# GpSimd's addition of the feed-forward output, made one step later in the program

## The chip, the cores and the metric

The kernel runs on one core of a Trainium2 chip. The metric is the device time of one execution in microseconds (us); the median of three runs is given. The program is written engine by engine: TensorE (PE in the profile), VectorE (DVE), ScalarE (ACT), GpSimd (POOL) and SyncE (SP, which issues the transfers) each have an instruction stream of their own, in the order in which it is written, and wait for each other by semaphores only.

## The reference

One adaptive-layernorm block on x of 8 batches x 512 tokens x 256 channels, in float32. The inputs c and wmod give six rows per batch (shift, scale and gate for each half; the gates are kept at least 0.25 away from zero). Cut to what matters:

```python
h = layernorm(x) * (1 + ca) + sa
q, k, v, a, g = split(h @ w_in.T, 5)               # 16 heads of 16 channels
q = q * rsqrt(mean(q * q per head) + eps)
u = tanh(k) * v;  a = clip(sigmoid(a + 2), 0.6, 0.9995)
memory = scan over tokens, in chunks of 64: decay a, input u
y = sigmoid(g) * (q * memory) + (1 - sigmoid(g)) * v
x = x + ga * (y @ w_out.T)                         # first residual
h = layernorm(x) * (1 + cb) + sb
hid = silu(h @ gate.T) * (h @ up.T)                # 1024 hidden channels, ternary weights
x = x + gb * (rmsnorm(hid) @ proj.T)               # second residual
```

## The kernel before

All of x stays on the chip in `x_all` (128 partitions x 8 batches x 4 token tiles x 256). The eight batches go through a software pipeline. A step (b, f) with f = b - 1 does the attention half of batch b, the feed-forward half of batch f up to its hidden values, and the end of batch f - 1, on all engines at once. Steps (0) and (1) and the step (2, 1) are written out, b = 3 to 6 run as a loop (`Fori`), and step (7, 6) is written out again with `last=True`, followed by a tail for batch 7. So the loop body runs four times.

VectorE in a step (`step`, L1064): the layernorm statistics of batch b + 1 (`first_ln`: four BN_STATS L795, four BN_AGGR L802, and `var_eps` = variance + eps, L807; not in the last step), `first_residual(f)` (L909, adds the attention output, which lies in PSUM, to x), the statistics of the second layernorm of f (L795, L802, L807 again), the decay's clamp and prefix scan of b (L832, L834, L837), `scale_ffn(f - 1)` (L955: four instructions that write the scaled feed-forward output of batch f - 1 into `ffn_g`), then k times v (`key_value`, L843), the low halves of h2 (`low_parts`, L826 on `ffn_in`), the memory scans (L852), the eight hidden tiles (`ffn_tiles`: L920 and L927), `query_scale` and `combine` (L885, L893, L896), the sums of squares (L951) and at the end the low halves of h1 of batch b + 1 (L826 on `h_lo`), each of which counts up `h1_ok`.

ScalarE meanwhile moves the ten projection tiles of b out of PSUM (`evacuate`, L544 to L555), normalises batch f (`normalise2`, L628, after GpSimd's `shift2`), makes h2 and its high half (L521, L523), and does silu and rounding for the hidden tiles (L594, L600). TensorE runs `project(b, f)` (L1286; the transposition of h2's source stands ahead of its tile 6), `gate_up` (L1352; its first group waits for h2's low halves, its second for the last query tile to have left PSUM), the sums for the query norm, `down` (L1379), and `output_projection(b)` (L1335, waits for `combine`).

GpSimd in a step (`step`, L421): `inverse_std_shift(b + 1)` (three small instructions, after `var_eps`), `second_shift(f)` (three, after the second statistics), `hidden_rs(f - 1)`, `second_residual(f - 1)` (L419: one addition of 128 x 1024 numbers, x_all plus `ffn_g`, in place; it waits for `scale_ffn(f - 1)` by `f_scaled`, and its end, `out_ok`, lets SyncE store the batch), and `query_norm(b)` (a Newton iteration of thirteen instructions on 128 x 64). There is one buffer `ffn_g`; `scale_ffn` of the next batch waits for `hidden_rs`, which stands behind the addition on GpSimd.

Of the kernel before, what the change touches and what calls it, by code (L numbers as in the profile page):

```python
# [6 lines left out]
def adaln_attention_ffn_kernel(nc, x, w_in, w_out, w_gate_up, w_proj, c, wmod, gate_rows, out):  # L7
# [16 lines left out]
    NC = D // P  # L24
# [21 lines left out]
    with ctx:  # L46
# [3 lines left out]
        def sem(name):  # L50
            return ctx.enter_context(nc.semaphore(name))
# [168 lines left out]
        h1_act, h1_ok, h2_act, h2_ok = sem("h1_act"), sem("h1_ok"), sem("h2_act"), sem("h2_ok")  # L220
# [83 lines left out]
        def x_of(b):  # L304

            if isinstance(b, int):
                return x_all[:, b]
            return x_all[:, bass.ds(b, 1)].rearrange("p b n m -> p (b n) m")
# [13 lines left out]
        def peeled(f):  # L322

            return isinstance(f, int) and f == 1
# [14 lines left out]
        def _(pool):  # L339
# [29 lines left out]
            def inverse_std(k, b, tiles=slice(0, NT)):  # L369

                pool.wait_ge(ln_stats[k], b + 1)
                pool.tensor_tensor(rstd[:, k, tiles], var_eps[:, k, tiles], half_neg[:, tiles],  # L372
                                   ALU.pow).then_inc(ln_rstd[k], 1)

            def inverse_std_shift(b):

                n = shifts(b)

                pool.wait_ge(ln_stats[0], b + 1)
                pool.tensor_tensor(mean_neg[:, :], meanvar[:, 0, :, 0], minus_one[:, :], ALU.mult).then_inc(ln_neg, 1)  # L380
                inverse_std(0, b)
                pool.wait_ge(ln_neg, n)
                pool.wait_ge(ln_rstd[0], b + 1)
                pool.tensor_tensor(shift[:, :], mean_neg[:, :], rstd[:, 0], ALU.mult).then_inc(ln_shift, 1)

            def second_shift(f):

                pool.wait_ge(ln_agg[1], f + 1)
                pool.tensor_tensor(mean_neg2[:, :], meanvar[:, 1, :, 0], minus_one[:, :], ALU.mult).then_inc(ln2_neg, 1)
                inverse_std(1, f)  # L390
                pool.wait_ge(ln2_neg, f)
                pool.wait_ge(ln_rstd[1], f + 1)
                pool.tensor_tensor(shift2[:, :], mean_neg2[:, :], rstd[:, 1], ALU.mult).then_inc(ln2_shift, 1)

            def query_norm(b):

                pool.wait_ge(seed_ok, b + 1)
                n0 = b * 3 * STEPS
                pool.tensor_tensor(q_rs[:, :].bitcast(i32), seed[:, :], seed_add[:, :].to_broadcast([P, QN]), ALU.add).then_inc(newton, 1)  # L399
                for k in range(3):  # L400
                    at = n0 + 1 + k * STEPS
                    pool.wait_ge(newton, at)
                    pool.tensor_tensor(nt_a[:, :], q_rs[:, :], q_rs[:, :], ALU.mult).then_inc(newton, 1)
                    pool.wait_ge(newton, at + 1)
                    pool.tensor_tensor(nt_b[:, :], nt_a[:, :], q_nms[:, :], ALU.mult).then_inc(newton, 1)
                    pool.wait_ge(newton, at + 2)
                    pool.tensor_tensor(nt_a[:, :], nt_b[:, :], newton_add[:, :].to_broadcast([P, QN]), ALU.add).then_inc(newton, 1)
                    pool.wait_ge(newton, at + 3)
                    pool.tensor_tensor(q_rs[:, :], q_rs[:, :], nt_a[:, :], ALU.mult).then_inc(
                        newton if k < 2 else qrs_ok, 1)  # L410

            def hidden_rs(f):
                pool.wait_ge(hms_ok, f + 1)
                pool.tensor_tensor(hid_rs[:, :], hid_ms[:, :], half_neg[:, :], ALU.pow).then_inc(hrs_ok, 1)

            def second_residual(f):
                pool.wait_ge(f_scaled, 4 * f + 4)
                xs = x_of(f)
                pool.tensor_tensor(xs, xs, ffn_g[:, :, :], ALU.add).then_inc(out_ok, 1)  # L419

            def step(b, f, last=False):  # L421

                if not last:
                    inverse_std_shift(b + 1)
                second_shift(f)
                if not peeled(f):
                    hidden_rs(f - 1)
                second_residual(f - 1)
                query_norm(b)
                if last:  # L430
                    for n in range(2):
                        inverse_std(1, b + n, slice(2 * n, 2 * n + 2))
                    hidden_rs(f)
# [24 lines left out]
            inverse_std_shift(2)  # L458
            hidden_rs(0)
            step(2, 1)  # L460
            with pool.Fori(3, B - 1) as i:
                step(i, i - 1)
            step(B - 1, B - 2, last=True)
            second_residual(B - 2)
            hidden_rs(B - 1)
# [1182 lines left out]
```

## Time and profile before

| what | value |
|---|---|
| runs | 420.0, 420.06, 420.88 us; median 420.06 |
| profiled execution | 417.99 us, its span 416.3 us |
| busy share of the span | PE 92%, DVE 88%, ACT 69%, POOL 29% |
| granted TensorE clock, mean | 0.992 |
| chain that ended last | PE 50%, DVE 18%, ACT 13%, issue 13%, POOL 4% |
| L419, seven times | 2.36 us each, at 135.9 to 391.5 |
| L843, sixteen times | 665 ns at the least, 680 ns median, 2485 ns at the most |

The span runs from the first to the last instruction that the profiler recorded; the time is that of the same execution with what lies around it. In the chain, followed back from the last instruction, "issue" is time for which the profile shows nothing that was waited for. The start of a loop step is 44.6 us behind the start of the one ahead of it.

### The profile page before, as it was taken

The page shows a single profiled execution, that of the slowest core. Times are in us where ns is not written, and L with a number is a line of the kernel's source. Part 1 is how long each engine was busy: PE and PEld are TensorE (multiplying, and loading weights), DVE is VectorE, ACT ScalarE, POOL GpSimd, SP SyncE. Part 2 cuts the span into 40 slices and gives each one's busy share as a digit, 9 for nine tenths or more (in the row PEclk, how much of TensorE's full clock was granted, in tenths as well). Part 3 has the DMA queues.
Part 4 walks back from the last instruction along what each step waited for, and adds up shares of the span by engine and source line. Part 5 has one row for each costly group of instructions (what it writes and reads, how often), then busy time and mean ns, then how long its engine had stood idle before and what let it go on. Part 6 is the DMA issues. An engine that isn't in the chain of part 4 may idle for free.

```text
span 416.3 us, 6884 instructions
## 1 busy us (share of the span) xinstructions
PE 382.7 (92%) x2257; PEld 235.8 (57%) x2257; DVE 364.8 (88%) x746; ACT 286.7 (69%) x512; POOL 121.4 (29%) x192
## 2 busy tenths in 40 slices
PE   4788799896999999899989999899989999999995
PEld 4435445633747577455845495357645675557554
DVE  5599997897997798989999989989898999897886
ACT  3479884868484695779568883978577959760491
POOL 3050740080210621515042603251152305251300
PEclk9899999989999999999999999999999999999999
DMA  7992020000000100010001000100010000000011
GB/s 265 395 348 104 1 104 0 2 1 2 0 0 2 54 0 2 0 50 2 2 0 50 0 0 0 50 0 0 0 42 9 0 0 18 33 2 2 16 36 50
DMA packets 13589, 17.07 MB, mean 41 GB/s; under 512 B 488, under 2 KB 12288, under 8 KB 13312
## 3 DMA queue, kind: packets, MB, share of 16 engines
q1 hardware_dynamic: 13568, 16.80, 11.6%
q8 instruction: 12, 0.20, 0.2%
q14 instruction: 9, 0.07, 0.1%
HBM read 12.59 MB, written 4.21 MB: 40 GB/s over the span
## 4 chain that ended last, share of the span: by engine, by line
PE 50%; DVE 18%; ACT 13%; issue 13%; POOL 4%; DMA 1%; DVEq 1%; ACTq 0%; POOLq 0%; SPq 0%
PE ring L1352 21%; PE rows L1379 9%; PE ring L1286 6%; DVE stats L795 4%; PE ring L1335 3%; PE rows L1315 2%; PE turn L1266 2%; POOL rstd L372 2%; PE ring L1359 2%; ACT ffn_in L628 2%; ACT kv L548 2%; ACT h_hi L523 1%; PE turn L1325 1%; DVE h_lo L826 1%; DVE meanvar L802 1%
## 5 line engine op out<-in xcount | busy, mean ns | idle before, releaser
L1352 PE MATMUL ring<-ffn_in,wguT 128*128 128x512 f16 x512 | 116.2, 383 | 6.1 <-DVE ffn_in L826 2.9
L1352 PEld LDWEIGHTS ring<-ffn_in,wguT 128*128 128x128 bf16 x512 | 49.5, 99 | 68.4 <-DVE ffn_in L826 5.5
L1286 PE MATMUL ring<-h_hi,win_hi 128*128 128x512 f16 x160 | 60.7, 379 | 1.4 <-ACT hidden_all L484 1.4
L1286 PE MATMUL ring<-h_hi,win_lo 128*128 128x512 f16 x160 | 60.6, 379 | 0.0
L1286 PE MATMUL ring<-h_lo,win_hi 128*128 128x512 f16 x160 | 60.6, 379 | 0.0
L594 ACT ACTIVATE wraw<-ring,now_f 128x512 f32<-128x512 f32 x64 | 44.2, 691 | 23.4 <-PE ring L1352 22.9
L1379 PE MATMUL rows<-wprojT,hidden_all 128*128 128x256 bf16 x480 | 55.2, 273 | 0.5 <-ACT wprojT L516 0.3
L920 DVE SCALAR_TENSOR_TENSOR wraw<-ring,now_f,wraw 128x512 f32<-128x512 f32 x64 | 47.5, 742 | 6.8 <-PE ring L1352 4.0
L1379 PEld LDWEIGHTS rows<-wprojT,hidden_all 128*128 128x128 f16 x480 | 46.7, 98 | 6.8 <-DVE hidden_all L927 0.8
L927 DVE TENSOR_TENSOR hidden_all<-wraw,hidden_all 128x512 f16<-128x512 f32 x64 | 45.5, 713 | 1.2 <-ACT hidden_all L600 1.1
L600 ACT ACTIVATE hidden_all<-wraw 128x512 f16<-128x512 f32 x64 | 39.8, 622 | 1.0 <-DVE wraw L920 0.9
L951 DVE TENSOR_TENSOR wraw<-wraw 128x512 f32<-128x512 f32 x42 | 26.9, 685 | 4.9 <-ACT wraw L606 4.6
L1335 PE MATMUL ring<-wout_ga,query 128*128 128x256 f32 x128 | 29.4, 382 | 1.1 <-issue 1.1
L544 ACT ACTIVATE decay<-ring,one_col,now_p 128x512 f32<-128x512 f32 x16 | 12.3, 768 | 23.2 <-PE ring L1286 23.2
L1286 PEld LDWEIGHTS ring<-h_hi,win_hi 128*128 128x128 f16 x160 | 16.0, 100 | 20.8 <-DVE h_lo L826 2.9
L399 POOL TENSOR_TENSOR q_rs<-seed,seed_add 128x64 int32<-128x64 int32 x8 | 5.8, 728 | 72.4 <-DVE seed L862 72.4
L606 ACT ACTIVATE wraw<-wraw 128x512 f32<-128x512 f32 x48 | 26.5, 619 | 0.0
L1335 PEld LDWEIGHTS ring<-wout_ga,query 128*128 128x128 f32 x128 | 23.5, 190 | 5.3 <-issue 1.9
L419 POOL TENSOR_TENSOR x_all<-x_all,ffn_g 128x1024 f32 (+1 forms) x7 | 16.5, 2356 | 34.0 <-DVE ffn_g L955 34.0
L1286 PEld LDWEIGHTS ring<-h_hi,win_lo 128*128 128x128 f16 x160 | 15.6, 98 | 18.9
L372 POOL TENSOR_TENSOR rstd<-var_eps,half_neg 128x4 f32<-128x4 f32 (+1 forms) x17 | 17.6, 1035 | 25.9 <-DVE var_eps L807 25.9
L1286 PEld LDWEIGHTS ring<-h_lo,win_hi 128*128 128x128 f16 x160 | 15.6, 98 | 15.7
(222 smaller groups left out, 717.3 us busy)
## 6 DMA issues: line engine op xcount, KB each, us to landing
x_all<-in_L_attn_x_dram SPq DMA_DIRECT2D x8, 512.0 KB, 9.8
out_dram<-x_all SPq DMA_DIRECT2D x7, 512.0 KB, 2.9
wraw<-in_L_ffn_w_gate_up_dram SPq DMA_DIRECT2D x1, 2048.0 KB, 13.5
gates<-gate_rows_dram SPq DMA_DIRECT2D x2, 1024.0 KB, 4.5
ffn_in<-in_L_wmod_dram SPq DMA_DIRECT2D x3, 512.0 KB, 7.9
wraw<-in_L_ffn_w_proj_dram SPq DMA_DIRECT2D x1, 1024.0 KB, 9.1
recur<-in_L_attn_w_in_dram SPq DMA_DIRECT2D x1, 768.0 KB, 5.5
recur<-in_L_attn_w_in_dram SPq DMA_DIRECT2D x2, 256.0 KB, 6.1
```

Source lines behind the costliest of these rows:

```text
L372: pool.tensor_tensor(rstd[:, k, tiles], var_eps[:, k, tiles], half_neg[:, tiles], ALU.pow).then_inc(ln_rstd[k], 1)
L594: act.activation(silu_g[:, m % 2], ring[2 * ((m + 1) % 2)][:, :], ACT.Silu, scale=now_f[:, 2 * NC:2 * NC + 1]).then_inc(silu_ok, 1)
L600: act.activation(hid_hl[:, m, :, 0], hid[:, m].rearrange("p (t c) -> p t c", c=P), ACT.Copy).then_inc(hi_ok, 1)
L606: act.activation(hid[:, m], hid[:, m], ACT.Square).then_inc(sq_ok, 1)
L795: dve.bn_stats(stats[:, k, t], x_of(b)[:, t]).then_inc(ln_own[k], 1)
L920: dve.scalar_tensor_tensor(hid[:, m], ring[2 * ((m + 1) % 2) + 1][:, :], now_f[:, 2 * NC + 1:2 * NC + 2], silu_g[:, m % 2], ALU.mult, ALU. ...
L927: dve.tensor_tensor(hid_hl[:, m, :, 1], hid[:, m].rearrange("p (t c) -> p t c", c=P), hid_hl[:, m, :, 0], ALU.subtract).then_inc(lo_ok, 1)
L951: dve.tensor_tensor(hid[:, dst], hid[:, dst], hid[:, src], ALU.add).then_inc(acc_ok, 1)
L1286: mm = pe.matmul(ring[n % 4][:, :], w, r[:, h, :], start=(k == 0), stop=(k == 5))
L1335: mm = pe.matmul(ring[2 + t // 2][:, (t % 2) * D:(t % 2 + 1) * D], q_t[:, h, t * P:(t + 1) * P], wout_ga[:, h, :], start=(h == 0), stop=(h ...
L1352: mm = pe.matmul(ring[2 * ((m + 1) % 2) + which][:, :], wguT[:, h, at:at + P], r[:, h, :], start=(k == 0), stop=(k == 3))
L1379: mm = pe.matmul(dst, hid_hl[:, m, t, part], wprojT[:, m, :], start=(m == 0 and part == 0), stop=(m == NH - 1 and part == 1))
```

## The change

`second_residual` leaves its place between `hidden_rs` and `query_norm` and goes to the front of the next step, behind a wait for that step's h1 low halves. The batch numbers shift: step (b, f) now adds batch f - 2. The step (2, 1) adds nothing. Since one addition more is then due in the last step, that step adds batch 4 at its front and batch 5 behind `query_norm`; batch 6 is added where it was.

```diff
             def step(b, f, last=False):
 
+                if not peeled(f):
+                    pool.wait_ge(h1_ok, b * NC + NC)
+                    second_residual(f - 2)
                 if not last:
                     inverse_std_shift(b + 1)
                 second_shift(f)
                 if not peeled(f):
                     hidden_rs(f - 1)
-                second_residual(f - 1)
                 query_norm(b)
+                if last:
+                    second_residual(f - 1)
                 if last:
                     for n in range(2):
                         inverse_std(1, b + n, slice(2 * n, 2 * n + 2))
```

The instruction streams of the other four engines are the same as before. On GpSimd, the loop body before (lines are those of the kernel before; `ISA` and `REGISTER_ALU` rows are waits and register arithmetic):

```order
L380 TENSOR_TENSOR mean_neg<-meanvar,minus_one 128x4
L372 TENSOR_TENSOR rstd<-var_eps,half_neg 128x4
L382 REGISTER_ALU
L384 TENSOR_TENSOR shift<-mean_neg,rstd 128x4
L389 TENSOR_TENSOR mean_neg<-meanvar,minus_one 128x4
L372 TENSOR_TENSOR rstd<-var_eps,half_neg 128x4
L391 REGISTER_ALU
L393 TENSOR_TENSOR shift<-mean_neg,rstd 128x4
L414 TENSOR_TENSOR hid_rs<-hid_ms,half_neg 128x4
L417 ISA
L419 ISA
L419 TENSOR_TENSOR x_all<-x_all,ffn_g 128x1024
```

and the same loop body now, from its first instruction on:

```order
L417 ISA
L419 ISA
L419 TENSOR_TENSOR x_all<-x_all,ffn_g 128x1024
L379 REGISTER_ALU
L380 TENSOR_TENSOR mean_neg<-meanvar,minus_one 128x4
L372 TENSOR_TENSOR rstd<-var_eps,half_neg 128x4
L382 REGISTER_ALU
L384 TENSOR_TENSOR shift<-mean_neg,rstd 128x4
L389 TENSOR_TENSOR mean_neg<-meanvar,minus_one 128x4
L372 TENSOR_TENSOR rstd<-var_eps,half_neg 128x4
L391 REGISTER_ALU
L393 TENSOR_TENSOR shift<-mean_neg,rstd 128x4
```

The addition went from behind the last of the small instructions to ahead of the first of them.

On GpSimd, from the end of the last step's query norm to the end of its program, before:

```order
L407 TENSOR_TENSOR nt_a<-nt_b,newton_add 128x64
L409 TENSOR_TENSOR q_rs<-q_rs,nt_a 128x64
L372 TENSOR_TENSOR rstd<-var_eps,half_neg 128x2 x2
L414 TENSOR_TENSOR hid_rs<-hid_ms,half_neg 128x4
L419 TENSOR_TENSOR x_all<-x_all,ffn_g 128x1024
L414 TENSOR_TENSOR hid_rs<-hid_ms,half_neg 128x4
```

and now:

```order
L407 TENSOR_TENSOR nt_a<-nt_b,newton_add 128x64
L409 TENSOR_TENSOR q_rs<-q_rs,nt_a 128x64
L419 TENSOR_TENSOR x_all<-x_all,ffn_g 128x1024
L372 TENSOR_TENSOR rstd<-var_eps,half_neg 128x2 x2
L414 TENSOR_TENSOR hid_rs<-hid_ms,half_neg 128x4
L419 TENSOR_TENSOR x_all<-x_all,ffn_g 128x1024
L414 TENSOR_TENSOR hid_rs<-hid_ms,half_neg 128x4
```

One addition has come in directly behind the query norm of batch 7.

## Rows read from the trace of the kernel before

**Rows 1.** Chain of waits, a loop step: start us, us, what.

```profile
252.19 1.31 DVE stats L795 x4
254.78 0.68 DVE x_all L909
...
257.61 1.17 POOL rstd L372
...
268.14 0.69 DVE ffn_in L826
268.87 3.19 PE ring L1352 x14
```

**Rows 2.** Timeline, GpSimd and VectorE: start us, us, engine, line, what, count [idle before].

```profile
261.08 1.64 DVE L955 SCALAR_TENSOR_TENSOR ffn_g<-rows,hid_rs,gates 128x256 f32<-128x256 f32 x4
...
262.90 2.36 POOL L419 TENSOR_TENSOR x_all<-x_all,ffn_g 128x1024 f32 x1 [2.35 <-DVE ffn_g L955]
263.32 3.09 DVE L843 TENSOR_TENSOR kv<-kv,v_t 128x512 f32<-128x512 f32 x2 [0.61 <-ACT v_t L550]
...
33.30 1.29 DVE L843 TENSOR_TENSOR kv<-kv,v_t 128x512 f32<-128x512 f32 x2 [0.35 <-ACT v_t L550]
```

**Rows 3.** Timeline, ScalarE and TensorE around the first gate_up groups, same step.

```profile
259.49 2.07 ACT L628 ACTIVATE ffn_in<-x_all,shift,rstd 128x256 f32 x4 [2.91 <-POOL shift L393]
...
266.31 0.81 ACT L523 ACTIVATE ffn_in<-turn,now_f 128x512 f16<-128x512 f32 x1
...
267.79 0.59 PE L1352 MATMUL ring<-ffn_in,wguT 128*128 128x512 f16 x2
...
269.26 0.76 ACT L555 ACTIVATE query<-ring,now_p 128x512 f32<-128x512 f32 x1
...
270.06 1.51 PEld L1352 LDWEIGHTS ring<-ffn_in,wguT 128*128 128x128 bf16 x8 [0.22 <-ACT query L555]
```

**Rows 4.** Timeline, VectorE at the start of the same step.

```profile
250.90 1.28 DVE L826 TENSOR_TENSOR h_lo<-h,h_hi 128x512 f16<-128x512 f32 x2
252.11 1.40 DVE L795 BATCH_NORM_STATS2 stats<-x_all 128x6 f32 x4
...
253.95 0.17 DVE L807 TENSOR_SCALAR var_eps<-meanvar 128x4 f32<-128x4 f32 x1
```

**Rows 5.** Timeline, three places where VectorE and GpSimd run side by side.

```profile
89.87 1.39 DVE L795 BATCH_NORM_STATS2 stats<-x_all 128x6 f32<-128x256 f32 x4
90.57 0.29 POOL L407 TENSOR_TENSOR nt_a<-nt_b,newton_add 128x64 f32<-128x64 f32 x1
...
56.31 0.74 POOL L448 TENSOR_TENSOR ffn_g<-ffn_g 8x256 f32<-8x256 f32 x1
56.49 0.58 DVE L757 TENSOR_SCALAR unpow<-pow 128x8 int32<-128x8 int32 x1
...
135.86 2.36 POOL L419 TENSOR_TENSOR x_all<-x_all,ffn_g 128x1024 f32<-128x1024 f32 x1 [18.58 <-DVE ffn_g L955]
136.70 0.75 DVE L920 SCALAR_TENSOR_TENSOR wraw<-ring,now_f,wraw 128x512 f32<-128x512 f32 x1 [0.92 <-PE ring L1352]
137.37 1.40 DVE L870 SCALAR_TENSOR_TENSOR recur<-gate,recur 128x512 f32<-128x512 f32 x1
```

**Rows 6.** Timeline, last step: end of the query norm, VectorE behind it, output projection.

```profile
369.33 0.81 POOL L409 TENSOR_TENSOR q_rs<-q_rs,nt_a 128x64 f32<-128x64 f32 x1
...
370.55 0.68 DVE L927 TENSOR_TENSOR hidden_all<-wraw,hidden_all 128x512 f16<-128x512 f32 x1
371.85 0.75 DVE L920 SCALAR_TENSOR_TENSOR wraw<-ring,now_f,wraw 128x512 f32<-128x512 f32 x1 [0.62 <-ACT wraw L594]
372.52 1.28 DVE L885 TENSOR_TENSOR query<-turn,query 128x512 f32<-128x512 f32 x2
...
374.91 1.28 DVE L896 TENSOR_TENSOR query<-query,recur 128x512 f32<-128x512 f32 x2
375.70 3.84 PE L1335 MATMUL ring<-wout_ga,query 128*128 128x256 f32 x16 [0.69 <-issue]
```

## The prediction

> **What bounds the kernel now.** I read the chain of waits first, in order of time, over one loop step (b = 5). It shows what a step hangs on: VectorE's statistics of the next batch, the first residual, the second statistics, GpSimd's root for them, ScalarE's normalisation, and at the end VectorE's second low half of h2, after which TensorE goes on [rows 1]. So VectorE stands in the chain twice: at the step's start, and just ahead of the first `gate_up` group. The start of the step is the place to which the addition moves.
>
> Next the timeline where the addition ran. It starts at 262.90, and the two multiplications k times v, which start beside it, take 3.09 us, where the same two elsewhere take 1.29 [rows 2]. VectorE is held by 3.09 - 1.29 = 1.80 us, until 263.32 + 1.80 = 265.12, that is 0.14 before the addition's recorded end at 265.26. The same stall can be seen elsewhere, and what is spared it too [rows 5]. An instruction with both inputs in SBUF (L870) is held, until about 0.12 before the addition's end. One with an input in PSUM (L920) beside the same addition is not. Four BN_STATS, one SBUF input each, take 1.39 us beside GpSimd's Newton steps, against 1.40 without [rows 4]. And, third, a TENSOR_SCALAR from SBUF to SBUF of only 8 columns takes 0.58 us beside a GpSimd instruction that ends at 57.05; `var_eps`, a TENSOR_SCALAR of 4 columns, takes 0.17 with GpSimd idle [rows 4, 5]. It was held too, until 57.07 - 0.17 = 56.90.
>
> **The change, part by part.** No instruction is added or taken away on any engine but a wait. Seven additions of 2.36 us stay; five move to the start of the following step, one to behind the last query norm, the last stays.
>
> *What the old place gives back.* VectorE gets its 1.80 us, but h2's low half cannot start before ScalarE's high half, which ends at 266.31 + 0.81 = 267.12 [rows 3]. So the second low half comes at about 267.85 in place of 268.83 [rows 1]. TensorE, which did two matmuls of the group from 267.79 (0.59 for both, the second 0.22 behind the first), could do the third at 268.22 and not at 268.87 [rows 1, 3]: 0.65 us earlier. Then the second group: its weights load only at 270.06, released by ScalarE's last query tile, which ends at 269.26 + 0.76 = 270.02 [rows 3]. Before, six matmuls from 268.87 also led to 270.17 (two take 0.59 and fourteen 3.19, so they start 0.217 apart) [rows 1, 3]. So the 0.65 us are handed to another wait at once. ScalarE has been without a pause since 259.49, and that start hangs on GpSimd's `shift2` [rows 3]. I take 0; at most 0.1 per step, the difference between 270.06 and 270.17. In the step (2, 1) nothing is gained either: only L870 was held there, by about 0.7 us, off the chain.
>
> *What the new place costs in the loop.* The addition waits for the second h1 low half, which ends at 250.90 + 1.28 = 252.18 [rows 4]. From release to start it took 0.18 us before (L955 ends at 262.72, start at 262.90) [rows 2]; with one more wait ahead of it I take 0.22. It then runs from 252.40 to 254.76. BN_STATS beside it are free by their row; the first residual has one input in PSUM and is free by L920's. Between them stands `var_eps` at 253.95 [rows 4], of the kind that was held. It gets through at 254.76 - 0.14 = 254.62, so 0.67 us late; from 0.63 with a start 0.18 after release to 0.81 with 0.36. The nearest row is the 8-column one, so I take the whole of it; the lower end is 0, if 4 columns slip through. Behind it on VectorE wait the first residual, the second statistics and, by them, GpSimd's root and ScalarE's start at 259.49, all in the chain [rows 1, 3]. From there on TensorE, ScalarE and VectorE pass the delay on; its only slack, TensorE's wait ahead of the transposition, waits for the same ScalarE. Four steps: 4 x 0.67 = 2.7 us, between 0 and 3.2.
>
> The Trainium skill, "SBUF — State Buffer", section "Who interferes with whom", speaks against this place: `tensor_scalar` from SBUF to SBUF may use both ports, and whichever engine comes first holds the pair for its whole instruction. To the letter `var_eps` would wait for the recorded end, 0.81 us, and the loop cost 3.2; the rows have the release 0.14 earlier, hence 2.7.
>
> GpSimd's own work is covered: `inverse_std_shift(b + 1)` is needed only in the hidden tiles, and takes some 1.5 us in the pause before the second statistics. SyncE's stores come a step later, the last two where there is time left: at nothing. In the last step there is no `first_ln`; the addition of batch 4 runs beside the first residual and four BN_STATS and ends before the `var_eps` there. Nothing.
>
> *What the last step costs.* The addition of batch 5 starts when the query norm ends, 369.33 + 0.81 = 370.14 [rows 6], and lets go at 370.14 + 2.36 - 0.14 = 372.36. At 370.55 VectorE issues L927, both inputs in SBUF: held for 1.81 us. Before, VectorE had paused 0.62 us ahead of L920, and this is absorbed. L927 takes 0.61 to the next, L920 0.67: L885 starts at 373.64 and not at 372.52, 1.12 later. `combine` (L896) and the output projection at 375.70, which waits for it, follow [rows 6], and the whole tail hangs on that. So 1.1 us; between 0 (the low half comes first and GpSimd waits) and 1.8 (the whole hold).
>
> *Sum.* 2.7 + 1.1 - 0 = 3.8 us. The profiled execution would go from 417.99 to 421.8. It lies 2.07 us below the median of the runs; against the median the forecast is 420.06 + 3.8 = **423.9 us**.
>
> **The rivals.**
> 1. *VectorE's relief reaches TensorE* (faster). Place: between the second and third matmul of `gate_up`. Price: 4 x 0.65 = 2.6 us back, less 1.1 in the last step: 418.6. For it: TensorE does stand there, released by VectorE [rows 1]. Against it: the load at 270.06 waits for ScalarE [rows 3], and `var_eps` must slip through. It decides if ScalarE's last query tile would be out by 269.5, where the relieved first group ends. Chance 0.08.
> 2. *Only the last step pays.* `var_eps` is too small to be held: +1.1, less up to 0.4 from the second group: 420.8 to 421.2. Against it stands the 8-column row [rows 5]. Chance 0.10.
> 3. *Only the loop pays*: L927 in the last step takes the port first, or TensorE absorbs it: 422.8. Chance 0.08.
> 4. *All statistics are held.* Then the second BN_STATS, at about 252.45, waits until 254.62: 2.2 us, four times, and 1.1: 430.0. Against it: the four BN_STATS that were not held [rows 5]. Chance 0.03.
> 5. *Nothing to be measured*: the delay finds slack that I do not see, or the addition's wait falls otherwise than the order of instructions tells. 420.1, chance 0.05.
>
> **How the numbers follow.** The forecast keeps 0.66. Its own range is 422.5 to 425.1 (the upper end 3.2 + 1.8). Taking in rivals 2 and 3, the range is 420.8 to 425.1; left out are rivals 1, 4 and 5, together 0.16. About 0.2%, 0.84 us, is what a measurement of this kernel can tell from no change. Faster by more than that: rival 1, 0.08. Within it: rival 5, and a part of rival 2, 0.08. Slower: 0.84.
>
> **What would show it.** In the timeline of the changed kernel: the addition 0.2 us behind the second h1 low half; `var_eps` there with 0.8 us in place of 0.17, in four steps; the k times v pair at 1.3 us; TensorE no longer waiting for VectorE's low half in `gate_up` but for ScalarE's query; loop steps 45.3 us long in place of 44.6; in the last step L927 with 2.5 us, and the output projection about 1.1 us later against its step. I am wrong if `var_eps` stays at 0.17 us, or if loop steps get no longer in spite of it.

## The result, and the profile after

The changed kernel takes 422.64 us (median of 19 runs, 419.6 to 425.73), the kernel before in the same sessions 419.61 (416.62 to 422.45). The ratio is 1.0069, with a 95% interval from 1.0042 to 1.0095: slower by 0.7%, some 2.9 us. The ratios here and below leave out the few executions in a slower state and compare all the others, so they are not the quotient of the two medians. The forecast was 3.8 us more, with a range that holds the time; the loop's term was too large.

The timeline of the changed kernel at the start of the loop step b = 5, VectorE and GpSimd at first, later ScalarE and TensorE around the first `gate_up` groups (columns: start us, us, engine, line, what, count, idle before and who ended it; lines behind the change are four higher than before):

```profile
253.44 1.29 DVE L830 TENSOR_TENSOR h_lo<-h,h_hi 128x512 f16<-128x512 f32 x2
254.64 1.40 DVE L799 BATCH_NORM_STATS2 stats<-x_all 128x6 f32 x4
255.01 2.35 POOL L419 TENSOR_TENSOR x_all<-x_all,ffn_g 128x1024 f32 x1 [14.36 <-DVE h_lo L830]
256.49 0.90 DVE L811 TENSOR_SCALAR var_eps<-meanvar 128x4 f32<-128x4 f32 x1
257.31 1.27 DVE L913 TENSOR_TENSOR x_all<-x_all,ring 128x512 f32 x2
...
262.61 2.07 ACT L632 ACTIVATE ffn_in<-x_all,shift,rstd 128x256 f32 x4 [3.48 <-POOL shift L393]
...
266.43 1.29 DVE L847 TENSOR_TENSOR kv<-kv,v_t 128x512 f32<-128x512 f32 x2 [0.61 <-ACT v_t L554]
...
270.90 1.89 PE L1356 MATMUL ring<-ffn_in,wguT 128*128 128x512 f16 x8
...
273.18 1.41 PEld L1356 LDWEIGHTS ring<-ffn_in,wguT 128*128 128x128 bf16 x8 [0.88 <-ACT query L559]
273.19 1.90 PE L1356 MATMUL ring<-ffn_in,wguT 128*128 128x512 f16 x8 [0.39 <-ACT query L559]
```

Four things are to be seen, against [rows 2 to 4]. The addition starts 0.28 us after the second low half of h1 (253.44 + 1.29 = 254.73). `var_eps` takes 0.90 us in place of 0.17: held for 0.73, until 256.49 + 0.90 - 0.17 = 257.22, that is 0.14 before the addition's recorded end at 257.36. The four BN_STATS beside the addition take 1.40, as ever, and the two halves of the first residual 1.27. And k times v is free: 1.29 in place of 3.09. Behind the first `gate_up` group next to nothing is left of that: that group now runs through without a gap (eight matmuls in 1.89), and TensorE then stands for ScalarE's last query tile, 0.39 us on the matmul side.

The steps' starts, from VectorE's timeline of the changed kernel (the first line belongs to the written-out step (2, 1), the second to the first loop step; the last is the first residual, with which the last step begins):

```profile
111.73 1.40 DVE L799 BATCH_NORM_STATS2 stats<-x_all 128x6 f32<-128x256 f32 x4
...
164.55 1.40 DVE L799 BATCH_NORM_STATS2 stats<-x_all 128x6 f32 x4
...
299.70 1.40 DVE L799 BATCH_NORM_STATS2 stats<-x_all 128x6 f32 x4
...
344.75 1.28 DVE L913 TENSOR_TENSOR x_all<-x_all,ring 128x512 f32<-128x512 f32 x2
```

and those of the kernel before (the line at 254.18 is the first residual of step b = 5):

```profile
110.15 1.39 DVE L795 BATCH_NORM_STATS2 stats<-x_all 128x6 f32<-128x256 f32 x4
...
162.97 1.40 DVE L795 BATCH_NORM_STATS2 stats<-x_all 128x6 f32 x4
...
254.18 1.28 DVE L909 TENSOR_TENSOR x_all<-x_all,ring 128x512 f32 x2
...
296.68 1.40 DVE L795 BATCH_NORM_STATS2 stats<-x_all 128x6 f32 x4
...
341.24 1.28 DVE L909 TENSOR_TENSOR x_all<-x_all,ring 128x512 f32<-128x512 f32 x2
```

A loop step is 45.05 us long ((299.70 - 164.55) / 3), and was 44.57: 0.48 more, 1.92 for four. Step (2, 1) is 52.82 us long in both. In the last step, the timeline of the changed kernel shows this:

```profile
373.62 2.36 POOL L419 TENSOR_TENSOR x_all<-x_all,ffn_g 128x1024 f32<-128x1024 f32 x1
374.06 2.46 DVE L931 TENSOR_TENSOR hidden_all<-wraw,hidden_all 128x512 f16<-128x512 f32 x1
...
377.11 1.27 DVE L889 TENSOR_TENSOR query<-turn,query 128x512 f32<-128x512 f32 x2
...
380.29 3.85 PE L1339 MATMUL ring<-wout_ga,query 128*128 128x256 f32 x16 [0.91 <-issue]
```

The low half of a hidden tile beside the addition (L931, L927 before) takes 2.46 us in place of 0.68 [rows 6]. From the step's first residual to the query scale it is 377.11 - 344.75 = 32.36 us, before 372.52 - 341.24 = 31.28: 1.08 more. The output projection follows by the same amount.

The two profiled spans differ by 4.6 us (416.3 and 420.9). 1.92 + 1.08 = 3.00 of it lie in the steps, 1.58 ahead of the first loop step (162.97 and 164.55). All of that is there when step (2, 1) begins (110.15 and 111.73), the first step in which the two kernels differ. TensorE's granted clock was lower ahead of it, by the stretches of the first 100 us (before, then changed; columns: busy us and count of PE, PEld, DVE, ACT, POOL, granted clock, DMA share, GB/s):

```profile
0.00:100.00 100.00, 82.43 (x448) 47.35 (x449) 82.24 (x202) 69.15 (x123) 33.08 (x64) 0.97 0.36 127
```

```profile
0.00:100.00 100.00, 83.99 (x437) 47.97 (x441) 80.68 (x200) 67.59 (x120) 32.76 (x64) 0.93 0.37 127
```

So the 1.58 us are no effect of the change, and the second experiment shows such a difference again. The 3.00 us of the steps are the 2.9 of the runs. Runs with the same mean granted clock say the same: at 0.996 the changed kernel took 419.6 us twice, and the kernel before, in the sessions of the experiments, 416.53 to 416.77 us in eight runs, so 2.8 to 3.1 less.

### The profile page after: what moved, and what is told of

The parts are those of the page before. It is cut to its first block, busy times and chain, and to the rows that moved or that the text cites. A ratio compares the mean times of both kernels' runs of the same rounds, so it can differ in the third digit from the quotient of the medians.

```text
span 420.9 us, 6884 instructions
## 1 busy us (share of the span) xinstructions
PE 386.5 (92%) x2252; PEld 237.4 (56%) x2257; DVE 361.2 (86%) x746; ACT 286.7 (68%) x512; POOL 121.1 (29%) x192
## 4 chain that ended last, share of the span: by engine, by line
PE 51%; ACT 19%; DVE 13%; issue 10%; POOL 3%; DMA 1%; DVEq 1%; ACTq 0%; POOLq 0%; SPq 0%
PE ring L1356 17%; PE rows L1383 9%; PE ring L1290 8%; DVE stats L799 4%; PE rows L1319 3%; PE ring L1339 3%; PE turn L1270 2%; POOL rstd L372 2%; ACT query L559 2%; PE ring L1363 2%; ACT ffn_in L525 2%; ACT ffn_in L527 2%; ACT ffn_in L632 2%; ACT gate L556 1%; DVE x_all L913 1%
## 5 line engine op out<-in xcount | busy, mean ns | idle before, releaser
L931 DVE TENSOR_TENSOR hidden_all<-wraw,hidden_all 128x512 f16<-128x512 f32 x64 | 47.3, 740 | 1.2 <-ACT hidden_all L604 1.1
```

Source lines behind the costliest of these rows:

```text
L931: dve.tensor_tensor(hid_hl[:, m, :, 1], hid[:, m].rearrange("p (t c) -> p t c", c=P), hid_hl[:, m, :, 0], ALU.subtract).then_inc(lo_ok, 1)
```

## The experiments

The theory: two holds, `var_eps` in four loop steps and a low half in the last one, make the whole loss. Step lengths are read from the profiles, from one row of BN_STATS to the next as above; they resolve a few hundredths, while a ratio has an interval of 0.3 to 0.4% to each side.

**1. Batch 5 added in the last step where it stood before.**

```diff
                     hidden_rs(f - 1)
-                query_norm(b)
                 if last:
                     second_residual(f - 1)
+                query_norm(b)
```

> The changed kernel, with batch 5 added in the last step where it stood before (ahead of the query norm). Theory H (two holds: var_eps in four loop steps, L927's successor in the last step): loop steps stay at 45.05 us, the last step gets its 1.08 us back; so about +1.9 us against the kernel before (ratio 1.0045). Rival S (the loss is not in the steps, but in the first 160 us, which were 1.6 us longer in the changed kernel's profile): nothing changes, +3.0 (1.007). Rival W (the new place as such costs, by its wait or by the company of statistics and first residual): as H here.

Measured: 422.04 us against 418.23, ratio 1.0077 (1.0043 to 1.0111). VectorE's timeline:

```profile
166.06 1.40 DVE L799 BATCH_NORM_STATS2 stats<-x_all 128x6 f32 x4
...
301.21 1.40 DVE L799 BATCH_NORM_STATS2 stats<-x_all 128x6 f32 x4
346.26 1.28 DVE L913 TENSOR_TENSOR x_all<-x_all,ring 128x512 f32<-128x512 f32 x2
355.28 3.07 DVE L847 TENSOR_TENSOR kv<-kv,v_t 128x512 f32<-128x512 f32 x2 [0.52 <-ACT v_t L554]
377.54 1.28 DVE L889 TENSOR_TENSOR query<-turn,query 128x512 f32<-128x512 f32 x2
```

The loop steps stay at 45.05, (301.21 - 166.06) / 3. The last step is back at 377.54 - 346.26 = 31.28, although k times v is held there again (3.07): in the last step that hold is off the chain, the one behind the query norm is on it. The ratio's interval holds the 1.0045 of the theory, and also the 1.007 of rival S; the rows decide. In this execution the first loop step begins at 166.06, 3.09 later than in the kernel before; that too is there already at the start of step (2, 1) (113.24 and 110.15).

**2. The kernel before, with only batch 5's addition behind the last query norm.**

```diff
-                second_residual(f - 1)
+                if not last:
+                    second_residual(f - 1)
                 query_norm(b)
                 if last:
+                    second_residual(f - 1)
                     for n in range(2):
```

> The kernel before, with only batch 5's addition moved behind the last query norm. H: loop steps 44.57 us as before, the pair of query-scale instructions of the last step 1.1 us later after its first residual, the output projection too; +1.1 us (ratio 1.0026). S: no change or +1.6, without a difference in the last step. A rival in which TensorE absorbs the hold: 0.

Measured: 421.49 us against 418.23, ratio 1.0042 (1.0008 to 1.0076). VectorE's timeline:

```profile
165.69 1.40 DVE L797 BATCH_NORM_STATS2 stats<-x_all 128x6 f32 x4
...
299.41 1.40 DVE L797 BATCH_NORM_STATS2 stats<-x_all 128x6 f32 x4
343.98 1.28 DVE L911 TENSOR_TENSOR x_all<-x_all,ring 128x512 f32<-128x512 f32 x2
373.29 2.47 DVE L929 TENSOR_TENSOR hidden_all<-wraw,hidden_all 128x512 f16<-128x512 f32 x1
376.34 1.27 DVE L887 TENSOR_TENSOR query<-turn,query 128x512 f32<-128x512 f32 x2
```

Loop steps of 44.57, a last step of 376.34 - 343.98 = 32.36: the tail's 1.08 us alone. Up to the last step every engine's instructions are those of the kernel before, and yet the first loop step begins at 165.69 and not at 162.97, with a clock of 0.91 in the first 100 us. So that much comes and goes with the execution, and rival S falls.

**3. `var_eps` of the next batch behind the first residual.** `add_eps` is the last instruction of `ln_combine`, which writes `var_eps`, with its wait, made a function of its own.

```diff
             def step(b, f, last=False):
                 if not last:
-                    first_ln(b + 1)
+                    for t in range(NT):
+                        ln_tile(0, b + 1, t)
+                    ln_combine(0, b + 1, eps=False)
                 first_residual(f)
+                if not last:
+                    add_eps(0, b + 1)
                 second_ln(f)
```

> The changed kernel, with var_eps of the next batch behind the first residual in place of ahead of it, so that it is issued after the addition has ended; the addition still stands beside the statistics and the first residual. H: var_eps 0.17 us, no delay, and 0.1 us of the old wait is saved: loop steps 44.47 us; the last step still pays 1.08; in all +0.7 (ratio 1.0017). W: loop steps stay at 45.05, +3.0 (1.007).

Measured: 418.31 us against 418.23, ratio 0.9982 (0.9951 to 1.0013). VectorE and GpSimd:

```profile
255.73 1.40 DVE L799 BATCH_NORM_STATS2 stats<-x_all 128x6 f32 x4
256.10 2.37 POOL L419 TENSOR_TENSOR x_all<-x_all,ffn_g 128x1024 f32 x1 [14.35 <-DVE h_lo L834]
257.46 1.25 DVE L917 TENSOR_TENSOR x_all<-x_all,ring 128x512 f32 x2
258.63 0.16 DVE L815 TENSOR_SCALAR var_eps<-meanvar 128x4 f32<-128x4 f32 x1
...
299.83 1.40 DVE L799 BATCH_NORM_STATS2 stats<-x_all 128x6 f32 x4
```

The addition still runs beside the statistics and the first residual, and nothing is held. So it was neither the place nor the wait, but this one instruction. The step is 44.10 us long, not the 44.47 expected: with `var_eps` out of the way the first residual starts 1.73 us after the statistics, and not 2.07 as before (254.18 - 252.11). The instruction and its wait had been 0.34 us of the chain, which I had not counted. So the expected 0.7 us more was wrong: four times 0.47 less in the loop, 0.21 less in step (2, 1), where `var_eps` moves too, and 1.08 more in the last step make 1.0 us less.

**4. Half an addition in the loop.** The addition at the front of the loop steps takes only two of the four token tiles; the feed-forward output of the other two is left out for batches 0 to 3.

```diff
-                    second_residual(f - 2)
+                    second_residual(f - 2, NT if last else 2)
```

> The changed kernel, with the addition at the front of the loop steps cut to two of the four token tiles (the feed-forward output of the other two is left out for batches 0 to 3). H: the addition takes some 1.2 us and ends before var_eps is issued, which stays at 0.17 us; loop steps 44.47 us, in all +0.7 (ratio 1.0017). W (what costs is the addition's company or its wait, whatever its length): loop steps about 45, or, where it goes by length, 44.8.

Measured: 420.07 us against 418.23, ratio 1.0037 (1.0000 to 1.0075). VectorE and GpSimd:

```profile
252.14 1.40 DVE L799 BATCH_NORM_STATS2 stats<-x_all 128x6 f32 x4
252.51 1.27 POOL L419 TENSOR_TENSOR x_all<-x_all,ffn_g 128x512 f32 x1 [14.36 <-DVE h_lo L830]
253.99 0.17 DVE L811 TENSOR_SCALAR var_eps<-meanvar 128x4 f32<-128x4 f32 x1
...
296.62 1.40 DVE L799 BATCH_NORM_STATS2 stats<-x_all 128x6 f32 x4
```

An addition that ends at 253.78, ahead of `var_eps`, costs nothing. The step is 44.48 us: with both holds gone, the old and the new, the loop gains 0.09 us a step. That is all that the old hold had been worth. With the last step's 1.08 it makes the expected 0.7 us more.

**5. Both repairs**: experiments 1 and 3 together.

> The changed kernel with both repairs: var_eps of the next batch behind the first residual, and batch 5 added where it stood before. H: loop steps as in the run with var_eps late, 44.10 us, the last step 31.28 from its first residual to the query scale; 4 x -0.47 = -1.9 us against the kernel before (ratio 0.9955). If a third cost of the addition's new place is still hidden, it comes out slower than that: about 1.000.

Measured: 417.06 us against 420.18, ratio 0.9909 (0.9868 to 0.9950). VectorE's timeline:

```profile
164.33 1.40 DVE L799 BATCH_NORM_STATS2 stats<-x_all 128x6 f32 x4
...
296.57 1.40 DVE L799 BATCH_NORM_STATS2 stats<-x_all 128x6 f32 x4
...
340.65 1.28 DVE L917 TENSOR_TENSOR x_all<-x_all,ring 128x512 f32<-128x512 f32 x2
...
371.93 1.28 DVE L893 TENSOR_TENSOR query<-turn,query 128x512 f32<-128x512 f32 x2
```

Loop steps of 44.08 us, a last step of 31.28; by the loop steps 4 x 0.49 = 1.96 us less, and 0.23 less in step (2, 1), where `var_eps` moves too (52.59 us in place of 52.82). That is 2.2 us, at the near end of the ratio's interval (2.1 us); the medians say 3.1. At a mean granted clock of 0.995 two runs took 414.4 and 414.66, against 416.53 and 416.67 at 0.996 in the kernel before: 1.9 to 2.3 less. No third cost shows.

**6. The order of the chain turned round.** If the step hangs on the way from the first residual to ScalarE's normalisation, the statistics of the next batch should not stand ahead of it. With the tail of experiment 1, on VectorE and GpSimd:

```diff
             def step(b, f, last=False):
-                if not last:
-                    first_ln(b + 1)
                 first_residual(f)
                 second_ln(f)
+                if not last:
+                    first_ln(b + 1)
...
-                if not last:
-                    inverse_std_shift(b + 1)
                 second_shift(f)
                 if not peeled(f):
                     hidden_rs(f - 1)
+                if not last:
+                    inverse_std_shift(b + 1)
```

> The changed kernel with batch 5 added where it stood before, and VectorE's first_ln(b + 1) moved from ahead of the first residual to behind the second statistics (GpSimd's inverse_std_shift(b + 1) accordingly behind hidden_rs). The addition then stands beside the first residual and the second statistics, and var_eps of those comes about 3.2 us into the step, after it has ended. H, if the chain from first residual to ScalarE's normalisation bounds the step: ScalarE's normalisation starts about 2 us earlier and a loop step is 1.5 to 2 us shorter, 42.6 to 43.1 us; in all -6 to -8 us (ratio 0.981 to 0.986). If TensorE or VectorE is the bound, 44 us or more, ratio above 0.993.

Measured: 408.55 us against 420.18, ratio **0.9737** (0.9700 to 0.9775): the fastest of all. The timeline:

```profile
245.60 1.28 DVE L913 TENSOR_TENSOR x_all<-x_all,ring 128x512 f32 x2
245.97 2.36 POOL L419 TENSOR_TENSOR x_all<-x_all,ffn_g 128x1024 f32 x1 [14.36 <-DVE h_lo L830]
248.78 0.17 DVE L811 TENSOR_SCALAR var_eps<-meanvar 128x4 f32<-128x4 f32 x1
250.51 2.07 ACT L632 ACTIVATE ffn_in<-x_all,shift,rstd 128x256 f32 x4 [0.43 <-POOL shift L393]
256.06 1.28 DVE L847 TENSOR_TENSOR kv<-kv,v_t 128x512 f32<-128x512 f32 x2
259.78 3.62 PE L1356 MATMUL ring<-ffn_in,wguT 128*128 128x512 f16 x16
...
288.01 1.27 DVE L913 TENSOR_TENSOR x_all<-x_all,ring 128x512 f32 x2
```

The addition now ends at 248.33, ahead of the second statistics' `var_eps`, which is free. ScalarE's wait for `shift2` shrinks from 2.91 us [rows 3] to 0.43, the first two `gate_up` groups run without a gap (sixteen matmuls in 3.62), and a step is 42.41 us long, 2.16 less than before and a little less than the 42.6 that I had named as the least. Between 160 and 340 us the profile shows TensorE busy for all of the 180 us, where it was 172.81 before: its own work now fills the loop. Four loop steps make 8.6 us; the written-out step (2, 1), which has the same swap, gives 0.8 (52.04 us in place of 52.82). So the rows account for 9.4 of the ratio's 11 us. Two runs at a mean granted clock of 0.995 (407.13 and 407.18) are 9.4 to 9.6 us below the eight at 0.996 of the kernel before; no row shows the rest.

**7. The same swap in the kernel before**, with every addition in its old place.

> The same swap in the kernel before, with every addition in its old place. H: the swap gains here too, but k times v is now held by the addition where VectorE has less slack: 43 to 44.2 us a loop step, in all -1.5 to -6 us (ratio 0.986 to 0.996), slower than the swap with the addition in its new place. If the hold at the old place never matters, the two swaps are equal.

Measured: 418.38 us against 420.18, ratio 0.9938 (0.9897 to 0.9979). The timeline:

```profile
253.56 1.28 DVE L909 TENSOR_TENSOR x_all<-x_all,ring 128x512 f32 x2
...
264.01 3.45 DVE L843 TENSOR_TENSOR kv<-kv,v_t 128x512 f32<-128x512 f32 x2
264.28 2.62 POOL L419 TENSOR_TENSOR x_all<-x_all,ffn_g 128x1024 f32 x1 [3.52 <-DVE ffn_g L955]
...
269.92 3.20 PE L1352 MATMUL ring<-ffn_in,wguT 128*128 128x512 f16 x14 [1.12 <-DVE ffn_in L826]
...
297.73 1.28 DVE L909 TENSOR_TENSOR x_all<-x_all,ring 128x512 f32 x2
```

A step takes 44.17 us. Here k times v comes right behind `scale_ffn`, the addition falls upon it, and TensorE stands 1.12 us within the first `gate_up` group for VectorE's low half. So once ScalarE is early, the hold at the old place does bound the step: with the swap, the addition's new place is worth 44.17 - 42.41 = 1.76 us a step in the two profiled executions, most of the 2.17 by which k times v is held here (3.45 against 1.28). In the kernel as it was, it is worth 0.1. One thing stays open: the rows give 2.4 us less than before (4 x 0.40 and 0.8 in step (2, 1)), which fits the ratio, but two runs at a mean granted clock of 0.996 took 412.8 us, 3.7 to 4.0 less than the kernel before at that clock. There the new place would be worth some 1.4 us a step; no trace shows such a run.

## Why the prediction was right, and where its size was off

- *The old place gives back nothing.* Right. The 0.65 us at `gate_up` went to the wait for ScalarE's query, as forecast (0.88 us on the load side). I took 0 and named 0.1 as the most; it was 0.1: the second group's load came 18.54 us into the step in place of 270.06 - 252.11 = 17.95 [rows 3, 4], 0.59 later, its first matmul only 0.49 (273.19 - 254.64 against 270.17 - 252.11).
- *`var_eps` is held by the addition, and by nothing else.* Right, shown by experiments 3 and 4. The hold was 0.73 us where I had 0.67; the addition started 0.28 us after its release, not 0.22.
- *Four times 0.67, 2.7 us.* This is the term that was mis-sized: 1.92. The step that failed is "from there on TensorE, ScalarE and VectorE pass the delay on", with the whole hold put in for the delay. Of the 0.73 us the first residual felt 0.59: it starts 0.82 us after `var_eps` is issued (257.31 - 256.49) and started 0.23 after it before. By the chain of waits the sequencer's steps for the first residual (its waits and register arithmetic) lie between the two: at 254.07 before, behind `var_eps`, and at 256.62 to 256.89 now, inside the hold. That they make up the 0.14 is read from these rows; no run takes them away. ScalarE's normalisation was 0.59 later too (7.97 us into the step, before 259.49 - 252.11 = 7.38). The 0.1 us above comes off that: 0.48. The forecast of 423.9 us lies 1.3 us above the time: 0.8 by this term, nearly all else by the kernel before, whose median was 420.06 ahead of the prediction and 419.61 beside the result.
- *The last step, 1.1.* Right: 1.08, by experiments 1 and 2, with L927's hold of 1.78 and the pause of 0.62 that takes up a part of it.
- *Rivals.* 1 (the relief reaches TensorE) is true only in another kernel, that of experiments 6 and 7. 2 and 3 fall by the rows, each naming only a part of the loss. 4 falls by the 1.40 us of BN_STATS. 5 falls by the interval.
- The Trainium skill, "SBUF — State Buffer", section "Who interferes with whom", says that `tensor_scalar` can take the pair of ports that VectorE shares with GpSimd, and that the first to issue keeps it for its whole instruction. The trace agrees down to four columns (0.90 us against 0.17), but the release was 0.14 us ahead of the recorded end. In experiment 7 VectorE's k times v, with two inputs in SBUF, came first (264.01 against 264.28), and GpSimd's addition took longer (2.62 us against 2.36).

## What to carry to other kernels

Moving a GpSimd instruction away from VectorE work that it held up paid here only where that work ended a wait: in the loop as it was, another wait stood 0.1 us behind it, and the gain came only when the chain ahead of that was cut. At the new place every VectorE instruction has to be looked at, the smallest too: one of 4 columns between two groups that were not held gave all of the loop's loss, 1.92 of 3.00 us, because it stood in the chain. When a step hangs on a chain, look first for work at its head that nobody needs soon: here four statistics, made at 252.11 in the kernel before, which ScalarE uses only when it normalises the next batch, from 277.50 on.

## What the runs showed of the hardware that was not expected

Half of the addition's columns take 1.27 us against 2.36. The same instruction stream reached the first loop step at 162.97 us in one execution and at 165.69 in another, with a granted clock of 0.97 and 0.91 over the first 100 us, while the loop steps of both were 44.57 us to the hundredth. All of the 2.72 us lay ahead of step (2, 1) (110.15 and 112.87).
